# A loop of two batches on TensorE, and another order of the second batch's turn

## What was changed

TensorE's loop runs six rounds of two batches where it ran three of four; the other engines keep their loops. In the second batch's turn each engine's order changes, and the h of batch 3 is transposed on TensorE (`A(at(3))`, read by `hT_hi_part` and `hT_lo_part`) and no longer sent through DRAM, so the first batch to go that way is batch 4. GpSimd takes its low parts (`low`) nearer to the high parts, with some splits of weights moved.

```diff
+def pair_at(b, i):
+
+    return 2 * i + b, i + b // 2, b % 2, 0, 0
...
SyncE
             def put_h(b):
 
-                sp.wait_ge(h_blocks, b - 2)
+                sp.wait_ge(h_blocks, b - 3)
                 put(h_blk, h_dram, h_put)
 
             def get_h(b):
-                sp.wait_ge(h_put, 16 * QUADS * (b - 2))
+                sp.wait_ge(h_put, 16 * QUADS * (b - 3))
                 get(h_feat, h_dram, h_got)
...
-            put_h(3)
+            sp.wait_ge(h_done, TPB * 4)
             load_rows1(4)
-            sp.wait_ge(whi_ready, NCH)
-            sp.wait_ge(wplo_ready, lo_count(NCH - 1, True))
-            get_h(3)
             sp.wait_ge(x1_ready, 2)
             mixer_rows(2)
             load_x(at(5))
+            sp.wait_ge(whi_ready, NCH)
+            sp.wait_ge(wplo_ready, lo_count(NCH - 1, True))
...
GpSimd
             low(s_step(0, 0), 0)
             split(11)
             low(s_step(0, 1), 1)
-            split(12)
+            split(12, 13)
             low(s_step(0, 2), 2)
-            split(13, 14)
+            split(14)
             low(s_step(0, 3), 3)
-            split(15)
             b = 1
-            split(16)
+            split(15, 16, 17)
+            low(s_step(b, 0), 0)
             rms_scale(at(2))
-            split(17)
-            low(s_step(b, 0), 0)
             ln2_scale(0)
-            split(18)
-            qk_scale(2)
-            split(19)
             low(s_step(b, 1), 1)
             ln1_scale(3)
+            qk_scale(2)
+            split(18)
             low(s_step(b, 2), 2)
+            split(19)
             split(20)
             low(s_step(b, 3), 3)
             split(21, 22)
...
             split(24, 25)
             low(g_step(0, 2), 2)
             split(26)
-            hT_lo_back(3)
             low(g_step(0, 3), 3)
             ln2_scale(1)
...
ScalarE
             high(s_step(0, 1), 1)
             tanh_s(0, 2)
-            split(12, 13)
+            split(12, 13, 14)
             high(s_step(0, 2), 2)
-            split(14)
             tanh_s(0, 3)
             split(15)
             high(s_step(0, 3), 3)
             split(16)
             yT_hi_part(at(1))
-            hT_hi_part(at(2))
             h_squares(at(2))
             b = 1
             tanh_s(b, 0)
             split(17)
+            hT_hi_part(at(2))
             high(s_step(b, 0), 0)
+            tanh_s(b, 1)
             split(18)
-            qk_part(at(2), 0, 1)
-            v_out_part(at(2), 0, 1)
-            qk_part(at(2), 1, 0)
-            v_out_part(at(2), 1, 0)
-            tanh_s(b, 1)
+            qk_part(at(2), 0, 0)
+            v_out_part(at(2), 0, 0)
+            high(s_step(b, 1), 1)
+            split(19)
+            qk_part(at(2), 1, 1)
+            v_out_part(at(2), 1, 1)
+            tanh_s(b, 2)
+            exp_part(at(2))
+            high(s_step(b, 2), 2)
             h2T_hi_part(0)
-            split(19)
-            exp_part(at(2))
-            high(s_step(b, 1), 1)
             ww_hi_part(at(2))
-            tanh_s(b, 2)
+            tanh_s(b, 3)
             split(20)
-            high(s_step(b, 2), 2)
+            tanh_q_part(at(2))
+            high(s_step(b, 3), 3)
             split(21)
-            tanh_s(b, 3)
+            tanh_g(0, 0)
+            hT_hi_part(at(3))
             split(22)
-            high(s_step(b, 3), 3)
-            tanh_q_part(at(2))
+            high(g_step(0, 0), 0)
+            tanh_g(0, 1)
             split(23)
-            tanh_g(0, 0)
-            high(g_step(0, 0), 0)
+            high(g_step(0, 1), 1)
+            tanh_g(0, 2)
             split(24)
-            tanh_g(0, 1)
-            high(g_step(0, 1), 1)
+            yT_hi_part(at(2))
             split(25)
-            yT_hi_part(at(2))
-            tanh_g(0, 2)
+            high(g_step(0, 2), 2)
+            tanh_g(0, 3)
             split(26)
-            high(g_step(0, 2), 2)
-            hT_hi_back(3)
-            tanh_g(0, 3)
             high(g_step(0, 3), 3)
...
VectorE
             def h_to_blocks(B):
                 ve.wait_ge(h_done, TPB * (B[0] + 1))
-                if later(B[0] - 3):
-                    ve.wait_ge(h_put, 16 * QUADS * (B[0] - 3))
                 blocks(h_blk, hx[:, B[4], :, :], h_blocks)
 
...
             b = 1
             x1_part(at(0), acc_d)
+            gated_s(b, 0)
             hT_lo_part(at(2))
             rms_prep(at(2))
-            gated_s(b, 0)
             ln2_stats(at(0))
             ln2_scaled(at(0))
+            gated_s(b, 1)
             ln2_h(0)
+            ln1_stats(at(3))
             qk_args(at(2))
-            gated_s(b, 1)
-            h2T_lo_part(0)
+            ln1_h(at(3))
+            gated_s(b, 2)
             wv_part(at(2))
             ww_sum_part(at(2))
+            h2T_lo_part(0)
             ww_lo_part(at(2))
-            ln1_stats(at(3))
-            gated_s(b, 2)
-            ln1_h(at(3))
+            gated_s(b, 3)
             cum_part(at(2))
             rec_part(at(2), 0)
-            gated_s(b, 3)
+            gated_g(0, 0)
             rec_part(at(2), 1)
-            ve.wait_ge(whi_ready, NST * 2 + 1)
-            ve.wait_ge(wplo_ready, lo_count(NST * 2, True))
-            h_to_blocks(at(3))
-            gated_g(0, 0)
+            hT_lo_part(at(3))
             y_part(at(2))
             gated_g(0, 1)
+            x1_part(at(1), acc_o)
             yT_lo_part(at(2))
-            x1_part(at(1), acc_o)
...
TensorE
             Y(at(1))
             O(0, 3)
-            A(at(2))
             b = 1
             S(b, 0, None)
-            Q(at(2), 0, 1, s_step(b, 0))
-            Q(at(2), 1, 0, s_step(b, 0) + 1)
-            S(b, 1, TPB * 2 + 1)
+            A(at(2))
+            S(b, 1, None)
+            Q(at(2), 0, 0, s_step(b, 0) + 1)
+            O(b, 0)
+            Q(at(2), 1, 1, s_step(b, 1) + 1)
+            S(b, 2, TPB * 2 + 1)
+            O(b, 1)
             N(0)
-            S(b, 2, TPB * 2 + 2)
-            O(b, 0)
+            S(b, 3, TPB * 2 + 2)
             T(at(2))
-            S(b, 3, None)
-            O(b, 1)
+            O(b, 2)
             G(0, 0)
-            O(b, 2)
+            A(at(3))
             G(0, 1)
             O(b, 3)
+            G(0, 2)
             Y(at(2))
-            G(0, 2)
             Dn(0, 0)
             G(0, 3)
             Dn(0, 1)
-            with pe.Fori(*LOOP) as i:
-                for k in range(2, 6):
-                    step(at(k, i))
+            with pe.Fori(2 * LOOP[0], 2 * LOOP[1]) as i:
+                for k in range(2, 4):
+                    step(pair_at(k, i))
```

More of the change, by code:

```diff
@@ L813, in hT_hi_back @@
             def hT_hi_back(b):
-                se.wait_ge(h_got, 16 * (b - 2))
+                se.wait_ge(h_got, 16 * (b - 3))
                 high_back(hT_hi, h_feat, hThi_ready)
```

## What the kernel has to compute

```python
h = _layernorm(x) * (1 + ca) + sa
qkv = _rms(h) @ w_qkv.T;  q, k, v = split(qkv);  q = _rms(q);  k = _rms(k)
w = jnp.exp(k)
y = sigmoid(q) * (cumsum(w * v, axis=1) / (cumsum(w, axis=1) + 1e-06))
u, g = split(y @ w_swiglu.T)              # 2 x 1024 features
x = x + ga * (h + u * silu(g) @ w_out.T)
h = _layernorm(x) * (1 + cb) + sb
x = x + gb * ((silu(h @ w_gate.T) * (h @ w_up.T)) @ w_down.T)   # 1024 hidden
```

## Where the time went without the edit

| what | before |
|---|---|
| median of 3 runs | 672.24 us (671.1 to 673.06) |
| the profiled execution, its time and its span | 670.72 us, 668.9 us |
| mean granted clock of TensorE | 0.994 |
| PE busy | 643.7 us (96%) |
| DVE busy | 532.7 us (80%) |
| ACT busy, POOL busy | 296.9 us (44%), 319.2 us (48%) |
| chain that ended last | PE 79%, DVE 12%, issue 4%, ACT 2%, DMA 2% |
| the four transposes of `Y(at(2))`, L1489 | 1.12 us, at the lower clock |
| instruction transfers, queues 8 and 14 | 0.77 MB and 0.12 MB |

### One profiled run, no edit

The page is one execution under the profiler, slowest core; times in us unless marked ns, Lnnn a source line. Parts: engine busy times, 40 slices in busy tenths (PEclk is TensorE's granted clock), DMA queues, the critical chain, the costliest instruction groups (busy, mean ns, idle before and its releaser), DMA issues.

```text
span 668.9 us, 14213 instructions
## 1 busy us (share of the span) xinstructions
PE 643.7 (96%) x5099; PEld 621.7 (93%) x5099; DVE 532.7 (80%) x927; ACT 296.9 (44%) x678; POOL 319.2 (48%) x267
## 2 busy tenths in 40 slices
PE   8989888999999998999999998999999999999997
PEld 6678887999999998999999998999999999999997
DVE  6898977888788787878878886887988788587464
ACT  6755335354353533535353542435345353533222
POOL 5595465454454544444444544345554444434322
PEclk9998989999999999999999999999999999999999
DMA  8443014233232322424231232413224232212100
GB/s 320 149 137 119 2 47 112 63 83 93 72 119 72 93 57 61 102 72 119 66 93 49 83 91 74 116 41 93 68 75 107 56 103 56 50 36 70 46 21 21
DMA packets 49406, 55.29 MB, mean 83 GB/s; under 512 B 5648, under 2 KB 30480, under 8 KB 49344
## 3 DMA queue, kind: packets, MB, share of 16 engines
q1 hardware_dynamic: 49344, 54.40, 28.8%
HBM read 39.60 MB, written 14.78 MB: 81 GB/s over the span
## 4 chain that ended last, share of the span: by engine, by line
PE 79%; DVE 12%; issue 4%; ACT 2%; DMA 2%; POOL 1%; SPq 0%; DVEq 0%; ACTq 0%; POOLq 0%
PE bank L1406 15%; PE bank L1407 15%; PE bank L1408 15%; PE bank L1431 7%; PE bank L1432 7%; PE bank L1433 7%; PE bank L1511 3%; PE bank L1509 3%; PE bank L1510 3%; DVE act L987 2%; DVE act L991 1%; DMA stage<-h_blocks_dram 1%; DVE den L1142 1%; DVE hx L1034 1%; DVE ww_lo L1126 1%
## 5 line engine op out<-in xcount | busy, mean ns | idle before, releaser
L527 POOL TENSOR_TENSOR a_lo<-act,a_hi 128x512 fp32r<-128x512 f32 x127 | 177.1, 1395 | 238.3 <-ACT a_hi L693 238.2
L693 ACT ACTIVATE a_hi<-act 128x512 fp32r<-128x512 f32 x127 | 80.1, 631 | 214.1 <-DVE act L991 214.0
L1406 PE MATMUL bank<-yT_hi,w_hi 128*128 128x256 f32 x512 | 144.3, 282 | 5.5 <-issue 5.5
L1407 PE MATMUL bank<-h2T_lo,w_hi 128*128 128x256 f32 x512 | 143.8, 281 | 0.0
L1406 PE MATMUL bank<-h2T_hi,w_hi 128*128 128x256 f32 x512 | 143.6, 280 | 0.2 <-DVE act L991 0.2
L1407 PE MATMUL bank<-yT_lo,w_hi 128*128 128x256 f32 x512 | 143.7, 281 | 0.0
L1408 PE MATMUL bank<-yT_hi,w_lo 128*128 128x256 f32 x512 | 143.6, 280 | 0.0
L1408 PE MATMUL bank<-h2T_hi,w_lo 128*128 128x256 f32 x512 | 143.5, 280 | 0.0
L1431 PE MATMUL bank<-w_hi,a_hi 128*128 128x256 f32 x496 | 139.5, 281 | 1.7 <-POOL a_lo L527 1.1
L1432 PE MATMUL bank<-w_lo,a_hi 128*128 128x256 f32 x496 | 139.6, 281 | 0.0
L1433 PE MATMUL bank<-w_hi,a_lo 128*128 128x256 f32 x496 | 139.4, 281 | 0.0
(11 more groups left out here) (140 smaller groups left out, 1080.0 us busy)
## 6 DMA issues: line engine op xcount, KB each, us to landing
rows<-mod_rows SPq DMA_DIRECT2D x30, 256.0 KB, 3.8
stage<-weights SPq DMA_DIRECT2D x27, 256.0 KB, 4.7
h_blocks_dram<-stage SPq DMA_DIRECT2D x108, 64.0 KB, 1.8
stage<-h_blocks_dram SPq DMA_DIRECT2D x27, 256.0 KB, 3.1
hx<-x SPq DMA_DIRECT2D x16, 256.0 KB, 4.0
x_again<-x SPq DMA_DIRECT2D x16, 256.0 KB, 3.9
out<-x SPq DMA_DIRECT2D x15, 256.0 KB, 2.5
y_blocks_dram<-stage SPq DMA_DIRECT2D x52, 64.0 KB, 1.8
```

The lines of the kernel that those rows point to most:

```text
L527: pool.tensor_tensor(a_lo[:, s, :], act[:, s % NACT, :], a_hi[:, s, :].bitcast(F32), ALU.subtract).then_inc(alo_ready, 1)
L693: se.activation(a_hi[:, s, :], act[:, s % NACT, :], ACT.Copy).then_inc(ahi_ready, 1)
L1406: pe.matmul(out, w_hi[:, c:c + P], hi, start=k == 0, stop=False)
L1407: pe.matmul(out, w_hi[:, c:c + P], lo, start=False, stop=False)
```

## Measured

The kernel now needs 2.6% less time.

| what | before | after |
|---|---|---|
| median of 4 runs | 672.5 us (671.1 to 673.06) | 655.01 us (654.34 to 655.44) |
| ratio | | 0.9739, 95% interval 0.9722 to 0.9757 |
| the profiled execution, its time and its span | 670.72 us, 668.9 us | 654.62 us, 652.8 us |
| mean granted clock | 0.994 | 0.997 |
| PE busy | 643.7 us (96%) | 640.4 us (98%) |

The kernel got 17.5 us faster, where 674.7 us had been forecast. The starts of `T` are read from the timeline of TensorE. Each batch has one, so their distances are a ruler along the span. `T` of batch 3, the first in the loop, comes 10.4 us earlier. From there on the distance is 38.6 us per batch in both kernels, except where the loop before jumped back: there it was 41.2 and 42.1 us, together 6.1 us too long. With 10.4 us that is 16.5 us, and the last `T` came 16.5 us earlier.

What follows compares the result with a forecast made beforehand. TensorE, 96% busy, was taken to bound the kernel. From 672.2 us, 5.8 us came off for the second batch's turn and loop start and 8.3 us were added for loop jumps: 674.7 us, between 666 and 678.

Steps and rivals of the forecast that it cites:

- What bounds the kernel: Whole span: TensorE bounds the kernel, busy for 96% of it, so its idle time is what counts.
- The jump back: TensorE's loop: five jumps in place of two, each with a 2.75 us wait that nothing hides, adding 8.3 us.
- way to the other side: Loop jump: with half the instructions TensorE finds the start at once, 5.5 us go, 661 to 666 us; faster 0.25.
- The turn of the second batch: Second batch's turn and loop start: 7.6 us of TensorE's waits and lower clock go, net 5.8 us off.
- ScalarE's stand at the landed h: Ahead of batch 3's two `Q`: ScalarE's 5.6 us stand looks like the 3.0 us wait's cause; `A(at(3))` removes it.
- `Y` moved behind a `G` step: Second batch's turn: `Y` behind `G(0, 2)` loses its 2.7 us wait for y and 1.4 us of lower clock.
- `T` keeps most of its wait: Second batch's `T`: waited 2.4 us, its chain is hardly shorter now, so only 0.5 us off.
- 1 us of new waits: Second batch's turn and loop start: new waits in the new order give back 1 us.
- 0.8 us for four more transposes: Second batch's turn and loop start: four more transposes give back 0.8 us, estimated from `Y(at(2))`'s 1.12 us.
- What an idle gap costs: TensorE's gaps: jumps priced at 2.75 us of wait each; lower clock, 1.4 us, counted only behind `Y`'s wait.

## Afterwards

### Why the prediction was wrong

The main cause in two halves: 6 to 7 of the 17.5 us come from TensorE's loop of two batches, whose instructions aren't fetched again at each jump back, and about 10 us from the new order of the second batch's turn, which took away nearly all of TensorE's waits there. With the loop of four put back alone the kernel took 662.29 us against 655.01; with the loop of two put alone into the kernel before it took 664.88 us, against 672.5 us before. By the starts of `T` (the matmul pair of the cumulative sum, once a batch) the two jumps of the kernel before had cost 6.1 us.

- **What bounds the kernel: right.** TensorE did. Of the 16.1 us by which the spans differ, 12.8 us are its idle time and 3.3 us less busy time. The distance from one `T` to the next is 38.6 us in the loop, before and after.
- **The jump back, priced at 2.75 us each for five jumps, 8.3 us more: wrong, and the step that failed.** The two gaps and their place were read rightly, and a price per jump was carried over to a body of another length. That the other engines waited on TensorE there holds for VectorE alone: in the microsecond from 257 us it stood, but ScalarE was busy throughout and GpSimd for 0.39 us. The profile before had another figure to weigh, 0.77 MB of instruction transfers. With a body of two batches it is 0.26 MB and no jump has a gap: between 155 and 550 us the kernel before fetched 31 packets of instructions, 0.51 MB, and the changed kernel none. With a body of three batches it is 0.79 MB, and each of three jumps costs 2.1 to 3.8 us of `T` distance; with four it is 0.77 MB and 2.6 to 4.7 us a jump. (The dearest of these, 3.8 and 4.7 us, hold 1.7 and 1.6 us of lower clock behind the gap.) So the cost hangs on whether the body is still held. The limit lies between 0.10 MB (two batches) and 0.15 MB (three), estimates from the bytes saved per round. The Trainium skill, "Runtime: NRT & Kernel Launch", section "Instruction fetch mechanics", gives TensorE an instruction memory of 128 KiB, refilled in blocks of 16 KiB. The traces agree: 128 KiB lies between the two estimates, and the 16 packets carry 0.26 MB, 16 KB each. The Trainium skill says in the same section of "Runtime: NRT & Kernel Launch" that a taken branch stalls for a fetch when its target isn't in the current window of two such blocks. Here the trace differs, and the measurement decides: a jump back over about 0.10 MB, some six blocks by the estimate above, fetched nothing and left no gap. The prediction named this mechanism as its way to the other side, at 661 to 666 us for the whole change, with a chance of about a quarter. The mechanism came true, and the time of 655.01 us still lies below that range, mostly as the turn gave more than was counted.
- **The turn of the second batch, 5.8 us off: right in direction, 10.2 us in size.** The loop of four in the new order took 662.29 us, and 672.5 less that is 10.2 us. By the start of `T` of batch 3, 10.4 us had come off. The traces give what the sum mis-sized: 1.9 us more of the wait of `T`, 1.0 us of new waits that didn't come, 0.5 us for the transposes, and time that each gap costs beyond its idle time.
  - *ScalarE's stand at the landed h makes the 3.0 us ahead of `Q`: right.* With the h of batch 3 through DRAM again the kernel took 658.15 us, 3.1 us more, and ScalarE stood 5.2 us.
  - *`Y` moved behind a `G` step takes 2.7 us of wait and 1.4 us of lower clock: right sum, wrong reason.* With `Y` put back the kernel took 655.11 us, no more. The wait went because y is done 10.1 us after `T` starts and not 16.5 us. VectorE's timelines show why: it now reads the sums of `T` 0.8 us after `T` starts and not 5.0 us, as the statistics and the scaling of batch 3's h are done ahead of them, and one gated step fewer stands between the sums and y. No run put VectorE's order back alone, so this is read and not tested. The clock of 80 to 90 us rose from 0.86 to 1.00 with it.
  - *`T` keeps most of its wait, 0.5 us off: wrong.* All 2.4 us went. This needed the order of GpSimd too: with that put back `T` of batch 2 waited 1.1 us and an `O` step 1.5 us.
  - *GpSimd's order was given no term: with the items right before and behind this one, the miss in the sum.* With its order of before put back alone the kernel took 659.31 us, 4.3 us more; it is what kept off the wait of `T` and new ones. By the distance of `T` 4.2 us, of which 0.9 us went once the scale of batch 3 stood early enough for VectorE; the other 3.3 us come with low parts held up behind splits of weights and scales.
  - *1 us of new waits, 0.8 us for four more transposes: too much.* Between 60 and 630 us TensorE waits 1.0 us in all, in three short waits like those of the kernel before. The added transposes hold it from 77.1 to 77.4 us, 0.3 us; the estimate was taken from transposes at the lower clock.
- **What an idle gap costs: too low.** The gaps at the jumps were 2.3 and 3.1 us idle, and the distances of `T` were 2.6 and 3.5 us longer: 0.3 to 0.4 us more per gap than the idle time says, at a clock of 1.00. With the loop of four put back alone, a gap of 2.9 us cost 4.7 us, as the clock behind it was 0.68 over 5 us. The kernel before had ten gaps between 40 and 120 us, the changed one four.

The h of batch 3, GpSimd's order and the place of `Y` undone together cost 9.0 us (664.03 us), where the single ones add up to 7.5; from `T` of batch 1 to the last `T` it is 8.3 against 8.1 us, so the costs add. What is left to the kernel before with the loop of two (664.88 us) belongs to the other orders of TensorE, ScalarE and VectorE: 0.85 us by the times, 2.0 us from `T` to `T` (544.6 and 546.6 us). In the other direction, added one by one to the kernel before, the parts were not measured.

### What to carry to other kernels

Where a loop's engine shows gaps with no releaser at its jumps, look at the bytes of instruction transfers, and try a shorter body: if the bytes drop, the rounds had been fetched anew. Here a body of about 0.10 MB was free to repeat and one of about 0.15 MB was not. An engine's loop may have another length than those of its partners, as only the semaphores must agree. In a hand-ordered stretch, put a short operation that others wait for right behind what it needs, ahead of work that nobody waits for yet, and when one engine's order changes, let the others' follow.

### What the runs showed of the hardware

- A jump back with a body of two batches costs TensorE nothing that can be seen: the distances of `T` across the five jumps are the same 38.6 us.
- A gap doesn't always lower the clock. In the kernel before the gap of 2.7 us ahead of `Y` was followed by 3.4 us at half speed (0.79 over 86 to 94 us), in the same kernel with the loop of two batches the same gap by 6.9 us (0.57). With the h of batch 3 through DRAM a gap of 2.75 us that ended at 97.7 us was followed by none. Of the gaps at the jumps, those of 2.3 and 3.1 us in the kernel before were followed by none, while one of 2.9 us in the changed kernel with the loop of four was followed by 3.2 us (0.68 over 5 us), and one of 2.0 us with the loop of three by 3.4 us (0.66 over 5 us). The gap of 2.2 us at 51.5 us was followed by a fall in the changed kernel and by none with the loop of three batches. The windows of 50 to 55 us on TensorE (width, busy us, clock, DMA share, GB/s), first of the changed kernel:

```profile
50.00:55.00 5.00, 3.49 (x20) 0.76 0.24 59
```

then with the loop of three batches, which alters nothing before the loop:

```profile
50.00:55.00 5.00, 3.11 (x27) 1.00 0.15 52
```

What decides it these runs don't settle. It is worth 1.5 us (between the `T` of batch 1 and 2 37.2 and 35.7 us), so differences of that size between single executions are no sign of an edit.
